# Second layer's slots in another order, its last parts added in pairs, a third buffer for the scaled value parts

**Profiler page.** One profiled execution on the slowest core, in us unless ns is written; L12 is line 12 of the kernel. 1 busy time (PEld: TensorE's weight loads), 2 busy tenths in 40 slices (PEclk: granted clock), 3 DMA queues, 4 the chain that ended last, 5 costly groups with the idle time before them and its releaser, 6 DMA issues.

```text
span 393.3 us, 8916 instructions; the slowest of 8 cores (389.1 to 393.3 us)
## 1 busy us (share of the span) xinstructions
PE 360.0 (92%) x1945; PEld 276.8 (70%) x1945; DVE 292.7 (74%) x853; ACT 291.8 (74%) x855; POOL 236.6 (60%) x422
## 2 busy tenths in 40 slices
PE   6879999999999989988898999998888887999997
PEld 5646668787878778766567777655666765887876
DVE  3868977788887876778768888667985567787773
ACT  4369888988989878876578666666585677788863
POOL 1066589999999899874736101000466456877773
PEclk9999999999999999999989999999999999999999
DMA  5775317381817066725313212210030054425320
GB/s 127 188 216 174 121 42 226 96 283 41 273 49 250 20 175 224 247 107 215 108 31 72 65 44 52 68 74 0 1 109 1 8 207 164 167 100 216 107 109 15
DMA packets 27974, 47.12 MB, mean 120 GB/s; under 512 B 2065, under 2 KB 22930, under 8 KB 23826
## 3 DMA queue, kind: packets, MB, share of 16 engines
q1 hardware_dynamic: 27778, 46.54, 37.1%
q10 hardware_dynamic: 144, 0.00, 0.0%
HBM read 26.81 MB, written 16.91 MB: 111 GB/s over the span
## 4 chain that ended last, share of the span: by engine, by line
PE 40%; POOL 25%; issue 12%; DVE 9%; ACT 7%; SPq 3%; DMA 2%; POOLq 1%; DVEq 0%; ACTq 0%
PE bank L558 7%; PE bank L560 6%; PE bank L559 6%; POOL vt L1739 5%; PE bank L829 4%; POOL ot L1763 4%; PE bank L816 4%; PE bank L798 4%; POOL wo L1733 3%; POOL ot L1764 3%; POOL vv L1745 3%; POOL xs L1765 3%; DVE vt L1476 2%; ACT vt L1045 2%; DMA rawv<-in_L_ffn_v_w 2%
## 5 line engine op out<-in xcount | busy, mean ns | idle before, releaser
L1476 DVE SCALAR_TENSOR_TENSOR vt<-bank,gate,vt 128x128 f32<-128x128 f32 x256 | 72.2, 344 | 32.3 <-ACT vt L1045 32.3
L1045 ACT ACTIVATE vt<-bank,gate 128x128 f32<-128x128 f32 x256 | 73.6, 387 | 7.6 <-POOL vsum L1740 4.9
L1739 POOL TENSOR_TENSOR vt<-vt 128x256 f32<-128x256 f32 x64 | 47.7, 746 | 42.5 <-DVE vt L1476 42.3
L1079 ACT ACTIVATE ot<-bank,gn 128x128 f32<-128x128 f32 x192 | 55.2, 379 | 12.5 <-PE bank L560 11.2
L1491 DVE SCALAR_TENSOR_TENSOR ot<-bank,gn,ot 128x128 f32<-128x128 f32 x184 | 51.5, 343 | 7.0 <-ACT ot L1079 6.8
L558 PE MATMUL bank<-wv,xhl 128*128 128x512 f32 x108 | 44.2, 409 | 6.1 <-DVE ot L1491 2.9
L1520 DVE TENSOR_TENSOR pt<-bank,pt 128x512 fp32r<-128x512 f32 x48 | 33.0, 687 | 18.9 <-ACT pt L1067 18.9
L1559 DVE TENSOR_REDUCE mmax<-bank 128x1 f32<-128x512 f32 x64 | 41.1, 686 | 6.6 <-PE bank L798 6.2
L1163 ACT ACTIVATE pm<-bank 128x512 f32<-128x512 f32 x64 | 34.1, 607 | 15.0 <-PE bank L816 14.9
L558 PE MATMUL bank<-wo,chl 128*128 128x512 f32 x96 | 39.4, 410 | 5.6 <-ACT ot L1079 1.5
L560 PE MATMUL bank<-wv,xhl 128*128 128x512 f32 x108 | 42.5, 394 | 0.0
(11 more groups left out here) (206 smaller groups left out, 872.6 us busy)
## 6 DMA issues: line engine op xcount, KB each, us to landing
wv_split<-wv SPq DMA_DIRECT2D x8, 1024.0 KB, 6.0
wo_split<-wo SPq DMA_DIRECT2D x8, 1024.0 KB, 8.5
wo<-wo_split SPq DMA_DIRECT2D x8, 1024.0 KB, 5.6
wv<-wv_split SPq DMA_DIRECT2D x6, 1024.0 KB, 8.5
rawv<-in_L_ffn_v_w SPq DMA_DIRECT2D x8, 512.0 KB, 7.1
rawo<-in_L_ffn_o_w SPq DMA_DIRECT2D x8, 512.0 KB, 9.3
wv_third<-wv_split SPq DMA_DIRECT2D x2, 1024.0 KB, 6.6
alone_k<-qk SPq DMA_DIRECT2D x28, 64.0 KB, 2.0
```

Source lines behind the costliest of these rows:

```text
L1045: last = activation(vt[:, w % 2, e * P:(e + 1) * P], o[:, e * P:(e + 1) * P], ACT.Copy, scale=gate[:, f, k, h * E + e:h * E + e + 1])
L1079: last = activation(ot[:, u % 3, e * D:(e + 1) * D], o[:, e * D:(e + 1) * D], ACT.Copy, scale=gn[:, j % 2, k, e:e + 1])
L1476: last = v.scalar_tensor_tensor(o, p[:, e * P:(e + 1) * P], gate[:, f, k, h * E + G + e:h * E + G + e + 1], o, ALU.mult, ALU.add)
L1739: own.link(g_.tensor_tensor(a[:, 0:2 * P], a[:, 0:2 * P], a[:, 2 * P:4 * P], ALU.add))
```

**Timings so far.**

| what | us |
|---|---|
| time before, median of 3 (392.22 to 393.7) | 393.48 |
| the profiled execution's own time | 394.81 |
| its span on the slowest core (all cores: 389.1 to 393.3) | 393.3 |
| busy: TensorE / VectorE / ScalarE / GpSimd | 360.0 / 292.7 / 291.8 / 236.6 |
| chain that ended last, shares: TensorE / GpSimd / VectorE / ScalarE / issue | 40% / 25% / 9% / 7% / 12% |

**Reference program.**

```python
def ffn(x, q_w, k_w, v_w, o_w, sel_v_w, sel_o_w, route_scale):   # 8 heads, 8 experts, P = 128
    gate_v, gate_o = (sel_gate(x, w, rs) for w in (sel_v_w, sel_o_w))   # best 2 of 8 experts, dense
    q = einsum('bsd,hpd->bhsp', x, q_w); k = einsum('bsd,hpd->bhsp', x, k_w)
    xv = einsum('bsd,hedp->bshep', x, v_w)            # every expert
    v = einsum('bshep,bshe->bhsp', xv, gate_v)        # weighed by the gate
    att = softmax(einsum('bhqp,bhkp->bhqk', q, k) / sqrt(P))
    ctx = einsum('bhqk,bhkp->bqhp', att, v)
    weighted = ctx[:, :, :, None, :] * gate_o[..., None]
    return einsum('bshep,hepd->bsd', weighted, o_w)

x = x + 0.5 * ffn(layernorm(x))       # x: 4 x 512 x 128, f32
x = x + attention(layernorm(x))       # 16 heads of 8
x = x + 0.5 * ffn(layernorm(x))       # the second layer of the change: 8 heads again
```

**Patch.**

- On ScalarE, the outputs of an odd slot go ahead of the probability copy.
- On VectorE, the rest of a query (its low part) is made one slot later, behind the row minimum and ahead of the outputs.
- `vt` has three buffers instead of two, in both layers.
- At the end VectorE adds its scaled parts of the last two tiles in pairs, GpSimd does so with ScalarE's parts of the last tile, and TensorE sums two parts there in place of four.

```diff
@@ -247,7 +247,7 @@
         vsum = sb("vsum", [P, 4, P])
         vv = sb("vv", [P, 3, 2, QT, P], F32R)
         pp = sb("pp", [P, 2, S])
-        vt = sb("vt", [P, 2, G * P])
+        vt = sb("vt", [P, 3, G * P])
         ot = sb("ot", [P, 3, G * D])
 
         with nc.sbuf_tensor("pm", [P, HELD, S], F32) as pm, nc.sbuf_tensor("qk", [P, NG, 2, S], F32R) as qk:
@@ -312,9 +312,9 @@
             sem(n) for n in ("mv_ready sd_ready rstd_ready xn_ready xt_mm xt_ready x_hi prep_done lg_mm lg_exp value_gates "
                              "output_shares").split())
         (q_mm, q_hi, q_lo, s_mm, s_min, s_exp, t_mm, pt_act, pt_dve, av_mm, c_hi, c_lo, rden_ready, gn_ready,
-         v0_mm, v1_mm, o0_mm, o1_mm, v_act, v_dve, o_act, o_dve, v_fold, vv_hi, vv_lo, o_fold, last_scaled, result_mm) = (
+         v0_mm, v1_mm, o0_mm, o1_mm, v_act, v_dve, o_act, o_dve, v_fold, vv_hi, vv_lo, o_fold, half_folded, last_scaled, result_mm) = (
             sem(n) for n in ("q_mm q_hi q_lo s_mm s_min s_exp t_mm pt_act pt_dve av_mm c_hi c_lo rden_ready gn_ready "
-                             "v0_mm v1_mm o0_mm o1_mm v_act v_dve o_act o_dve v_fold vv_hi vv_lo o_fold last_scaled "
+                             "v0_mm v1_mm o0_mm o1_mm v_act v_dve o_act o_dve v_fold vv_hi vv_lo o_fold half_folded last_scaled "
                              "result_mm").split())
         result_ready = [sem(f"result_ready{k}") for k in range(OT)]
         (rows_laid, columns_copied, stack_hi, stack_ready, const_mm,
@@ -669,13 +669,15 @@
                 u = QTILES - OT + k
                 o = take("result", k, (6 + k,))[:, 0:D]
                 pe.wait_ge(o_act, u + 1)
-                for e in range(G):
+                if k == 1:
+                    pe.wait_ge(half_folded, 1)
+                for e in range((G, G // 2)[k]):
                     mm(o, ident[:], ot[:, u % 3, e * D:(e + 1) * D], start=(e == 0), stop=False)
                 pe.wait_ge(o_fold, QTILES - 2 * OT + k + 1)
                 mm(o, ident[:], xs[:, k, :], start=False, stop=False)
                 pe.wait_ge(last_scaled, k + 1)
-                for e in range(G):
-                    last = mm(o, ident[:], vt[:, k, e * P:(e + 1) * P], start=False, stop=(e == G - 1))
+                for e in range(G // 2):
+                    last = mm(o, ident[:], vt[:, k, e * P:(e + 1) * P], start=False, stop=(e == G // 2 - 1))
                 last.then_inc(result_mm, 1)
 
             def warm(i):
@@ -1038,11 +1040,11 @@
                 act.wait_ge(v0_mm, w + 1)
                 if w in (0, FULL, FULL + PRELUDE_TILES):
                     act.wait_ge(value_gates, (0, FULL, FULL + PRELUDE_TILES).index(w) + 1)
-                if w >= 2:
-                    act.wait_ge(v_fold, w - 1)
+                if w >= 3:
+                    act.wait_ge(v_fold, w - 2)
                 o = place("values0", w)
                 for e in range(G):
-                    last = activation(vt[:, w % 2, e * P:(e + 1) * P], o[:, e * P:(e + 1) * P], ACT.Copy,
+                    last = activation(vt[:, w % 3, e * P:(e + 1) * P], o[:, e * P:(e + 1) * P], ACT.Copy,
                                       scale=gate[:, f, k, h * E + e:h * E + e + 1])
                 last.then_inc(v_act, 1)
 
@@ -1222,12 +1224,15 @@
                     values_hi(FULL + s + V_AHEAD - 1)
                 if s + V_AHEAD < FULL:
                     values(FULL + s + V_AHEAD)
+                u = output_tile(s - O_BEHIND_2)
+                if u is not None and s % 2 == 1:
+                    outputs(u)
                 if second_tile(s - 1 + SCORES_AHEAD) is not None:
                     copy_pt(second_tile(s - 1 + SCORES_AHEAD))
                 if 0 <= s + V_AHEAD - 2 < FULL - 2:
                     values_hi(FULL + s + V_AHEAD - 2)
-                if output_tile(s - O_BEHIND_2) is not None:
-                    outputs(output_tile(s - O_BEHIND_2))
+                if u is not None and s % 2 == 0:
+                    outputs(u)
                 if s == LAST_CONTEXT_SLOT:
                     context(HEADS - 1)
                 if k == 3 and g + 2 < H:
@@ -1472,7 +1477,7 @@
                     dve.wait_ge(v_act, w + 1)
                 p = place("values1", w)
                 for e in range(*part):
-                    o = vt[:, w % 2, e * P:(e + 1) * P]
+                    o = vt[:, w % 3, e * P:(e + 1) * P]
                     last = v.scalar_tensor_tensor(o, p[:, e * P:(e + 1) * P],
                                                   gate[:, f, k, h * E + G + e:h * E + G + e + 1], o,
                                                   ALU.mult, ALU.add)
@@ -1506,7 +1511,9 @@
                 for e in range(G):
                     last = v.tensor_scalar_mul(vt[:, k, e * P:(e + 1) * P], p[:, e * D:(e + 1) * D],
                                                gn[:, j % 2, k, G + e:G + e + 1])
-                last.then_inc(last_scaled, 1)
+                own.link(last)
+                a = vt[:, k, :]
+                v.tensor_tensor(a[:, 0:2 * P], a[:, 0:2 * P], a[:, 2 * P:4 * P], ALU.add).then_inc(last_scaled, 1)
 
             def result(k):
 
@@ -1676,6 +1683,8 @@
                     pt_rest(second_tile(s - 2 + SCORES_AHEAD))
                 if s + SCORES_AHEAD > 0 and second_tile(s + SCORES_AHEAD) is not None:
                     row_max(second_tile(s + SCORES_AHEAD))
+                if k == 0 and 1 <= g < H - 1:
+                    query(H + g + 1)
                 u = output_tile(s - O_BEHIND_2 - 1)
                 if u is not None and u < QTILES - OT:
                     outputs(u)
@@ -1687,8 +1696,6 @@
                     context(H + context_slot(s, 1))
                 if s == LAST_CONTEXT_SLOT + 1:
                     context(HEADS - 1)
-                if k == 3 and g + 2 < H:
-                    query(H + g + 2)
             for k in range(OT):
                 last_outputs(k)
             result(1)
@@ -1735,7 +1742,7 @@
 
             def fold_values(w):
                 pool.wait_ge(v_dve, w + 1)
-                a = vt[:, w % 2, :]
+                a = vt[:, w % 3, :]
                 own.link(g_.tensor_tensor(a[:, 0:2 * P], a[:, 0:2 * P], a[:, 2 * P:4 * P], ALU.add))
                 g_.tensor_tensor(vsum[:, w % 4, :], a[:, 0:P], a[:, P:2 * P], ALU.add).then_inc(v_fold, 1)
 
@@ -1890,6 +1897,9 @@
                     fold_outputs(u)
                 if s + V_AHEAD < FULL:
                     fold_values(FULL + s + V_AHEAD)
+            pool.wait_ge(o_act, QTILES)
+            a = ot[:, (QTILES - 1) % 3, :]
+            g_.tensor_tensor(a[:, 0:2 * D], a[:, 0:2 * D], a[:, 2 * D:4 * D], ALU.add).then_inc(half_folded, 1)
 
 
 # ---- launch: core c has batch c // 2, its own half of the tokens first
```

**Predicted.** Late in the second layer TensorE's own work bounds; earlier, its waits for a bank VectorE frees. 393.5 - 2.9 (query pairs) - 1.2 (buffer) - 1.0 (end) = 388.4 us, range 385.5 to 391.3.

**After the run.** New time over old: 0.9887, so faster.

The changed kernel takes 389.51 us (median of 8 runs, 387.86 to 391.33) against 393.77 us (median of 8 runs) of the kernel before, measured together: a ratio of 0.9887, 95% interval 0.9865 to 0.9909, or 4.26 us less.

What follows compares the result with a forecast made beforehand.

Steps and rivals of the forecast that it cites:

- The regime: Second layer: late, TensorE has no gaps; until about 332 us, in odd output slots, it waits for a bank VectorE frees.
- The pairs with a query: Second layer, two slot pairs making a query: 8.64 us against 6.77 without; 1.45 us saved each, 2.9 us in all.
- 0.42 us of the query stays in the loop: VectorE, query pairs: the query still stands ahead of the outputs, so 0.42 of the extra 1.87 us stays.
- The pairs without a query: Second layer: these slot pairs keep their 6.77 us, as that loop runs over the copy and VectorE either way.
- The buffer: Third value buffer: ScalarE starts without the fold of two tiles earlier; of TensorE's 1.40 us wait, 1.2 us goes.
- The end: Last sums: 12 of 40 passes go (1.6 us), but VectorE's two adds of 0.57 us limit the gain to 1.0 us.
- The way to slower: ScalarE's outputs (1.14 us) overflow its idle time, delaying four pairs: about 398 us; chance of over 0.5% slower 0.04.

**Why the prediction held, and which of its terms did not.**

The main cause of the 4.26 us is the order of the work on two engines in the slots of the second layer: with the two moves alone (the query's rest behind the row minimum on VectorE, the outputs ahead of the probability copy on ScalarE) the stretch from the second residual add to the copy of the result took 118.96 us instead of 122.33, 3.37 of the 4.24 us that it lost in all. The paired end brought the other 0.9, the third buffer nothing.

- **The regime was read rightly.** The forecast said that late in the layer TensorE has no gaps and only the earlier odd slots can give time. In the trace before TensorE is busy for the whole of 346.8 to 377.6 us. From its last early stop (332.34 us before, 328.47 after) to the last output product nothing changed: 54.20 us before, 54.26 after.
- **The pairs with a query: forecast 2.9 us, found 2.91.** The forecast named VectorE's wait of 3.92 us in front of the query, with the rest of the probabilities, the row minimum and the outputs queued behind it. ScalarE's copy, which that rest needs, was finished at 305.75, and the query began at 307.36, so for the last 1.6 us ready work stood behind it. The Trainium skill says in "PSUM — Partial Sum Buffer", Engine vs sequencer instructions, that "ScalarE/VectorE/GpSimdE queues are strict FIFO". The trace agrees: the rest began at 307.70, behind the query. The two pairs went from 7.93 and 8.64 us to 6.46 and 7.20; the forecast had taken both at 8.64. It did not split the gain between the moves. Over the whole stretch the query's move alone took 2.63 us out, ScalarE's order alone 2.13, both 3.37: each shortens the time to the same bank, the first by taking the query out of the way, the second by bringing the query's high part sooner, and together they reach the point where TensorE no longer waits.
- **"0.42 us of the query stays in the loop": the number fitted, the reason fell.** By this step a pair with a query would still be paced by VectorE, at 6.77 + 0.42 = 7.19 us. The second such pair took 7.20, but TensorE shows no wait in it, nor in the first, which took 6.46: there VectorE had freed the bank at 307.71 and TensorE came at 307.90. With the query put behind the outputs as well, the stretch lost only 0.12 us and not 0.84. TensorE's own work in that pair, which has a context and a query more, is the limit, so the agreement was luck.
- **The pairs without a query keep their time, nearly as forecast.** They took 6.77 us before and 6.70 and 6.67 after. The forecast spoke only of a bank that VectorE frees; before, TensorE waited there 0.68 us for ScalarE's outputs and then 0.30 for VectorE's, after, once, 1.19 us (at 314.60) behind copy, rest, row minimum and outputs.
- **The buffer: forecast 1.2 us, found 0.** This is the step that failed. TensorE's 1.40 us behind ScalarE's value parts is still 1.40 in the changed kernel (at 301.44), and with the buffer alone the stretch is 122.34 us against 122.33. The forecast took it that ScalarE came late because of the fold of two tiles earlier. The trace does name GpSimd's fold for a wait of 0.64 us of ScalarE there (at 299.17), but the releaser is inferred: the fold of two tiles earlier was over at 296.68, and the one that ended just before is of one tile earlier, which ScalarE need not wait for. The wait stayed at 0.64 us when the buffer took the condition away. ScalarE's list has the context, which waits for TensorE, a value tile, and the exponents (0.70 us) ahead of the value tile in question; that these make it late is read from the trace, and no run moved them. The Trainium skill says in "Perfetto Trace Analysis", Optimization Strategy, that a gap that repeats on the busy engine can mean too little SBUF or PSUM for the next tile. The gap that repeats here is TensorE's wait for banks that VectorE frees, 3.2 us in four waits from 298 to 334 us; one more SBUF buffer left it at 3.2, and no run added a PSUM bank.
- **Slot 3, not forecast: 0.25 us.** The query's move also puts a row minimum sooner ahead of the first output tile; TensorE's wait for the exponents there fell from 0.89 (at 295.23) to 0.50 us (at 294.31). It is 0.51 us with the query's move alone and 0.88 with ScalarE's order alone.
- **The end: forecast 1.0 us, found 0.93, by another path.** The forecast let two adds of VectorE, 0.57 us each by another line, set the end. They took 0.50 and 0.43 us, and the second was over at 385.29; TensorE's last passes began at 385.61, straight behind its own passes from 384.87, which had waited 0.18 us for GpSimd's add of ScalarE's parts. The last sums are 36 passes in the trace before, where the forecast counted 40, and 24 after. Eight of them take 0.89 us (386.77 to 387.66), so 12 fewer are worth some 1.3 us by an estimate from these rows, and the time until GpSimd's add is done takes back about 0.4. That this came to nearly the same 1.0 is luck.
- **The way to slower did not come about.** The forecast feared that ScalarE's outputs would delay the copy. In the changed kernel the outputs are over at 303.72, and the copy (304.35) still waited 0.64 us for TensorE.

So the sum was 5.1 us where 4.24 came: 1.2 too much for the buffer, some 0.4 too little for the orders and slot 3. The time stayed in the range because the range, 385.5 to 391.3 us, was wide enough to hold it without the buffer's term.

**What to carry to other kernels.**

Where engines take their lists in order, look for an instruction that waits for another engine while ready work stands behind it, and price its move by the chain to the bank or buffer that the busiest engine waits for. Two moves on one chain need not add up (here 2.63 and 2.13 us gave 3.37), and the gain ends where the busiest engine's own work fills the slot, so that work is to be counted per slot before a remainder is priced. A releaser that the trace infers is a suspicion when several waits end close together: read from the program which condition the instruction waits for, and from the trace when that condition was met (here 2.5 us before the instruction began). When work is moved from one engine to several at the end of a kernel, follow each of them to the last instruction: the one priced need not be the one that ends last.

**What the runs showed beyond that.**

The spread over the cores lies ahead of the second layer: in the profiled execution the second residual add came at 264.77 to 268.19 us on the eight cores of the changed kernel, and from there to the result it took 118.00 to 118.13 us on each. Differences of some 0.1 us could be read from a stretch that begins at such a point, while the ratios of the whole times have intervals of about ±0.2% (0.8 us).
